# Order of the loads and statistics at the front, and the last four token tiles as one batch

### What does this kernel compute?

```python
def _wkv(time_decay, time_first, k, v):      # B=8, T=256, C=512
    w = -jnp.exp(time_decay)
    u = time_first
    def step(carry, kv_t):
        aa, bb, pp = carry
        kt, vt = kv_t
        ww = u + kt
        q = jnp.maximum(pp, ww)
        e1 = jnp.exp(pp - q)
        e2 = jnp.exp(ww - q)
        y_t = (e1 * aa + e2 * vt) / (e1 * bb + e2)
        ww2 = pp + w
        q2 = jnp.maximum(ww2, kt)
        e1b = jnp.exp(ww2 - q2)
        e2b = jnp.exp(kt - q2)
        return (e1b * aa + e2b * vt, e1b * bb + e2b, q2), y_t
    ...

def ffn(hidden_states, gate_w, w1, b1, w2, b2):  # E=8, D=512, DFF=2048
    x = hidden_states.reshape(-1, d)
    router_logits = x @ gate_w.T
    _, sel = jax.lax.top_k(router_logits.sum(axis=0), 2)
    rw = jax.nn.softmax(router_logits[:, sel], axis=1)
    h = jax.nn.gelu(jnp.einsum('nd,kdf->knf', x, w1[sel]) + b1[sel][:, None, :])
    y = jnp.einsum('knf,kfd->knd', h, w2[sel]) + b2[sel][:, None, :]
    return jnp.einsum('nk,knd->nd', rw, y)

x = x + _wkv(time_decay, time_first, layernorm(x), ctx_2048)
x = x + ffn(layernorm(x), gate_w, w1, b1, w2, b2)
```

### What does the change do?

The context of group 0 is now loaded ahead of group 1 of x. The statistics of tiles 4 to 7 move from ahead of the loop into step 1, between the first product with the values and the first scan; tiles 8 and 9 are taken in step 2, 10 and 11 in step 3, and 12 to 15 as before in steps 4 to 7. The norms of group 1 on GpSimd come together in step 2, and the split of the gate weights moves to step 4. At the other end tiles 12 to 15 leave the loop: their y is transposed together in step 18, their residuals are summed together in step 19, their four squares and one Ln and one Exp for all four stand behind step 20 on ScalarE, their norms are done by VectorE instead of GpSimd, and their transposes use four banks. All four router products come behind the transposes, and one reduction makes the logits of all four. Tiles 0 to 11 keep their lags.

```diff
@@ -46,6 +46,7 @@
...
 LAG_LOGIT = 11
+FIRST_STATS = {1: (4, 5, 6, 7), 2: (8, 9), 3: (10, 11)}
 U_MAX = 78.0
...
@@ -171,6 +172,7 @@
...
         junk = arena_s[:, 2 * C:3 * C]
+        x2last = arena_t[:, TU:TU + GB * C].rearrange("p (t c) -> p t c", t=GB)
 
...
@@ -193,6 +195,7 @@
...
         psM = ps[:, 7, :]
+        psL = [ps[:, 5, :], ps[:, 6, :], ps[:, 4, :], ps[:, 0, :]]
         psA = [ps[:, n, :] for n in range(FT)]
...
@@ -291,7 +294,8 @@
...
         assert LAG_TURN_Y >= LAG_RATIO + CT - 1
-        STEPS = TILES + LAG_LOGIT
+        LAST = TILES - GB
+        STEPS = LAST + LAG_LOGIT
 
...
@@ -300,6 +304,10 @@
...
             return s - lag if 0 <= s - lag < TILES else None
+
+        def early(s, lag):
+
+            return s - lag if 0 <= s - lag < LAST else None
 
...
@@ -345,11 +353,19 @@
...
                 sp.dma_start(xa[:, t, :], x_v[:, t, :]).then_inc(d_x0[t], 16)
-            for g in range(NG):
-                if g + 1 < NG:
-                    sp.dma_start(xa[:, (g + 1) * GB:(g + 2) * GB, :],
-                                 x_v[:, (g + 1) * GB:(g + 2) * GB, :]).then_inc(d_x[g], 16)
+            def load_x(g):
+                sp.dma_start(xa[:, g * GB:(g + 1) * GB, :], x_v[:, g * GB:(g + 1) * GB, :]).then_inc(d_x[g - 1], 16)
+
+            def load_v(g):
                 sp.dma_start(vn[:, g * GB:(g + 1) * GB, :], v_v[:, g * GB:(g + 1) * GB, :]).then_inc(d_v[g], 16)
+
+            load_v(0)
+            load_x(1)
+            load_x(2)
+            load_v(1)
+            load_x(3)
+            load_v(2)
+            load_v(3)
 
...
@@ -444,27 +460,33 @@
...
 
...
+            def split_gate():
+                pool.wait_ge(c_g3, 1)
+                nc.gpsimd.tensor_copy(g3[:, :, 0, :], gT[:, :, :]).then_inc(c_g3, 1)
...
 
...
                     ratio(at(s, LAG_RATIO))
-                if at(s, LAG_NORM) is not None:
-                    second_norm(at(s, LAG_NORM))
+                if early(s, LAG_NORM) is not None:
+                    second_norm(early(s, LAG_NORM))
                 g, j = s // GB + 1, s % GB
-                if g < NG and j < 3:
+                if g == 1 and j == 2:
+                    for t in range(GB, 2 * GB - 1):
+                        first_norm(t)
+                if 1 < g < NG and j < 3:
                     first_norm(g * GB + j)
...
                     denominator(at(s, LAG_STATES))
+                if s == GB:
+                    split_gate()
 
...
@@ -514,6 +536,25 @@
...
                 nc.scalar.activation(ek[:, j, :], psK[j % 2], ACT.Exp, bias=u_minus_c[:, j:j + 1]).then_inc(keys_ready, 1)
+
+            def last_variances():
+
+                for t in range(LAST, TILES):
+                    act.wait_ge(nm_ready, t + 1)
+                    act.wait_ge(sq_done, t)
+                    nc.scalar.activation(junk, xa[:, t, :], ACT.Square,
+                                         bias=nm[:, t:t + 1], accum_out=ssq[:, t:t + 1]).then_inc(sq_done, 1)
+                act.wait_ge(sq_done, TILES)
+                nc.scalar.activation(lnv2[:, LAST:TILES], ssq[:, LAST:TILES], ACT.Ln,
+                                     bias=eps[:, 0:1], scale=1.0 / C).then_inc(lnv2_done, 1)
+                act.wait_ge(lnv2_done, LAST + 1)
+                nc.scalar.activation(rs2[:, LAST:TILES], lnv2[:, LAST:TILES], ACT.Exp,
+                                     scale=-0.5).then_inc(rs2_ready, 1)
+
+            def last_high(t):
+                act.wait_ge(x2T_ready, t + 1)
+                nc.scalar.activation(xh[:, :, t * P:(t + 1) * P], psL[t - LAST].rearrange("p (k n) -> p k n", k=CT),
+                                     ACT.Copy, scale=X_SCALE).then_inc(xh_ready, 1)
 
...
@@ -554,10 +595,9 @@
...
             nc.scalar.activation(ebonus[:, :], bonus[:, :], ACT.Exp).then_inc(c_bonus, 1)
-            first_rstd(1)
             for s in range(STEPS):
-                if at(s, LAG_HIGH) is not None:
-                    high(at(s, LAG_HIGH))
+                if early(s, LAG_HIGH) is not None:
+                    high(early(s, LAG_HIGH))
                 if at(s, 0) is not None:
...
@@ -567,9 +607,15 @@
...
                     variance_and_inverse(None, TILES - 1)
-                    variance_and_inverse(at(s, LAG_RESIDUAL), None)
+                    variance_and_inverse(early(s, LAG_RESIDUAL), None)
                 else:
-                    variance_and_inverse(at(s, LAG_RESIDUAL), at(s, LAG_INVERSE))
+                    variance_and_inverse(early(s, LAG_RESIDUAL), at(s, LAG_INVERSE))
+                if s == 1:
+                    first_rstd(1)
+                if s == LAST + LAG_NORM:
+                    last_variances()
+            for t in range(LAST, TILES):
+                last_high(t)
 
...
@@ -705,6 +751,30 @@
...
 
+            def last_residuals():
+
+                for t in range(LAST, TILES):
+                    residual(t)
+                    minus_second_mean(t)
+
+            def last_norms():
+                dve.wait_ge(rs2_ready, LAST + 1)
+                for t in range(LAST, TILES):
+                    nc.vector.tensor_scalar(x2last[:, t - LAST, :], xa[:, t, :], nm[:, t:t + 1], rs2[:, t:t + 1],
+                                            ALU.add, ALU.mult).then_inc(x2n_ready, 1)
+
+            def last_low(t):
+                dve.wait_ge(xh_ready, t + 1)
+                nc.vector.scalar_tensor_tensor(xl[:, :, t * P:(t + 1) * P],
+                                               psL[t - LAST].rearrange("p (k n) -> p k n", k=CT), X_SCALE,
+                                               xh[:, :, t * P:(t + 1) * P], ALU.mult, ALU.subtract).then_inc(xl_ready, 1)
+
+            def last_logits():
+                dve.wait_ge(lg_mm, TILES)
+                nc.vector.tensor_reduce(logits[:, LAST:TILES, :],
+                                        psM[:, 0:GB * 3 * E].rearrange("p (t s e) -> p t e s", t=GB, s=3), AX_X,
+                                        ALU.add).then_inc(lg_done, 1)
+
             for t in range(GB):
...
@@ -724,17 +794,9 @@
...
 
-            dve.wait_ge(d_x[0], 16)
-            for t in range(GB, 2 * GB):
-                statistics(t)
-            for t in range(GB, 2 * GB):
-                aggregate(t)
-
             dve.wait_ge(c_pool, 6 + E)
...
             for j in range(CT):
-                if j == 1:
-                    minus_mean(1)
                 nc.vector.tensor_scalar(decay[:, j, :], mask[:, :], dcol[:, j:j + 1], None, ALU.mult).then_inc(c_dve, 1)
...
@@ -745,12 +807,13 @@
...
                     minus_mean(s // GB + 1)
-                n = s + 2 * GB
-                if n < TILES:
-                    dve.wait_ge(d_x[n // GB - 1], 16)
-                    statistics(n)
-
-                t, u = at(s, LAG_RESIDUAL), at(s, LAG_STATES)
+                new = FIRST_STATS.get(s, (s + 2 * GB,) if GB <= s < TILES - 2 * GB else ())
+                if s > 1:
+                    for n in new:
+                        dve.wait_ge(d_x[n // GB - 1], 16)
+                        statistics(n)
+
+                t, u = early(s, LAG_RESIDUAL), at(s, LAG_STATES)
                 if t is not None:
...
@@ -759,14 +822,26 @@
...
                     terms(u)
-                if n < TILES:
+                if s == 1:
+                    for n in new:
+                        dve.wait_ge(d_x[n // GB - 1], 16)
+                        statistics(n)
+                for n in new:
                     aggregate(n)
-                if at(s, LAG_LOW) is not None:
-                    low(at(s, LAG_LOW))
+                if s == 2:
+                    minus_mean(1)
+                if s == LAST + LAG_RESIDUAL:
+                    last_residuals()
+                if early(s, LAG_LOW) is not None:
+                    low(early(s, LAG_LOW))
                 if u is not None:
                     states(u)
-                if at(s, LAG_LOGIT) is not None:
-                    logit(at(s, LAG_LOGIT))
+                if early(s, LAG_LOGIT) is not None:
+                    logit(early(s, LAG_LOGIT))
+            last_norms()
+            for t in range(LAST, TILES):
+                last_low(t)
+            last_logits()
 
...
@@ -1030,12 +1105,22 @@
...
 
+            def last_turn_x(t):
+                pe.wait_ge(x2n_ready, t + 1)
+                if t < LAST + 2:
+                    pe.wait_ge(xl_ready, t - 1)
+                for k in range(CT):
+                    last = nc.tensor.transpose(psL[t - LAST][:, k * P:(k + 1) * P], x2last[:, t - LAST, k * P:(k + 1) * P],
+                                               ident[:, :])
+                last.then_inc(x2T_ready, 1)
+
             def router(t):
                 pe.wait_ge(xl_ready, t + 1)
-                wait(pe, lg_done, t)
+                wait(pe, lg_done, min(t, LAST))
+                col = max(t - LAST, 0) * 3 * E
                 for n, part in enumerate((xh, xl)):
                     for k in range(CT):
```

(39 more changed lines are left out.)

### What does the profiler show before the change?

The page is one execution under the profiler, slowest core; times in us unless marked ns, Lnnn a source line. Parts: engine busy times, 40 slices in busy tenths (PEclk is TensorE's granted clock), DMA queues, the critical chain, the costliest instruction groups (busy, mean ns, idle before and its releaser), DMA issues.

```text
span 809.6 us, 10485 instructions
## 1 busy us (share of the span) xinstructions
PE 734.3 (91%) x3513; PEld 356.1 (44%) x3513; DVE 412.7 (51%) x649; ACT 296.3 (37%) x459; POOL 170.0 (21%) x147
## 2 busy tenths in 40 slices
PE   3345469879999999999999999999999999999998
PEld 2335454334444444444444444444444444444443
DVE  6999968876355324542455235522552255223222
ACT  4556664342224322332234222422242224222220
POOL 2689940989840000000000000000000000000000
PEclk9565769989999999999999999999999999999999
DMA  9200005102000200030003000300030000000112
GB/s 323 96 2 0 1 1 182 52 3 101 1 1 4 101 0 1 0 104 0 0 0 104 0 0 0 104 0 0 0 104 0 0 0 1 0 1 7 47 52 104
DMA packets 17095, 30.27 MB, mean 37 GB/s; under 512 B 800, under 2 KB 2984, under 8 KB 17072
## 3 DMA queue, kind: packets, MB, share of 16 engines
q1 hardware_dynamic: 16896, 29.89, 10.6%
q10 hardware_dynamic: 176, 0.09, 0.0%
HBM read 25.78 MB, written 4.19 MB: 37 GB/s over the span
## 4 chain that ended last, share of the span: by engine, by line
PE 78%; DVE 8%; POOL 6%; issue 3%; DMA 2%; ACT 1%; SPq 0%; DVEq 0%; POOLq 0%
PE ps L1134 13%; PE ps L1136 13%; PE ps L1135 13%; PE ps L1093 12%; PE ps L1092 12%; PE ps L1091 12%; POOL arena_s L434 3%; DVE arena_v L955 2%; POOL arena_t L419 2%; POOL arena_y L428 1%; DMA xa<-in_x_dram 1%; DVE arena_t L675 1%; DVE arena_t L683 1%; POOL arena_y L440 1%; DVE bn L643 1%
## 5 line engine op out<-in xcount | busy, mean ns | idle before, releaser
L612 ACT ACTIVATE arena_t<-ps,bias,gsc 128x512 f32<-128x512 f32 x128 | 99.0, 774 | 339.0 <-PE ps L1093 339.0
L955 DVE SCALAR_TENSOR_TENSOR arena_v<-arena_t,scale,arena_v 128x512 f16<-128x512 f32 x128 | 108.3, 855 | 196.4 <-ACT arena_v L616 196.4
L1134 PE MATMUL ps<-arena_y,arena_v 128*128 128x512 f16 x512 | 195.0, 381 | 9.8 <-DVE xa L972 8.1
L1135 PE MATMUL ps<-arena_y,arena_v 128*128 128x512 f16 x512 | 194.8, 381 | 0.0
L1136 PE MATMUL ps<-arena_y,arena_v 128*128 128x512 f16 x512 | 194.8, 380 | 0.0
L1093 PE MATMUL ps<-xh,arena_y 128*128 (+1 forms) x496 | 188.0, 379 | 0.0
L1092 PE MATMUL ps<-xl,arena_y 128*128 (+1 forms) x496 | 188.0, 379 | 0.0
L1091 PE MATMUL ps<-xh,arena_y 128*128 (+1 forms) x496 | 188.0, 379 | 0.0
L972 DVE SCALAR_TENSOR_TENSOR xa<-ps,rwd,xa 128x512 f32<-128x512 f32 x128 | 95.1, 749 | 164.7 <-PE ps L1136 163.6
L616 ACT ACTIVATE arena_v<-arena_t,scale 128x512 f16<-128x512 f32 x128 | 92.4, 722 | 7.5 <-DVE scale L841 1.3
L1134 PEld LDWEIGHTS ps<-arena_y,arena_v 128*128 128x128 f16 (+1 forms) x512 | 50.2, 98 | 71.9 <-DVE xa L972 6.9
(11 more groups left out here) (131 smaller groups left out, 541.7 us busy)
## 6 DMA issues: line engine op xcount, KB each, us to landing
stage<-in_L_ffn_w_dram SPq DMA_DIRECT2D x15, 1024.0 KB, 5.2
arena_v<-in_ctx_dram SPq DMA_DIRECT2D x4, 1024.0 KB, 13.9
out_dram<-xa SPq DMA_DIRECT2D x16, 256.0 KB, 2.0
xa<-in_x_dram SPq DMA_DIRECT2D x3, 1024.0 KB, 11.9
xa<-in_x_dram SPq DMA_DIRECT2D x4, 256.0 KB, 3.6
stage<-in_L_ffn_w_dram SPq DMA_DIRECT2D x4, 256.0 KB, 3.6
arena_t<-in_L_ffn_b_dram SPq DMA_DIRECT2D x2, 256.0 KB, 7.0
b1rows<-in_L_ffn_b_dram ACTq DMA_DIRECT2D x1, 64.0 KB
```

The lines of the kernel that those rows point to most:

```text
L612: nc.scalar.activation(g32[:, f, :], psA[f], ACT.Gelu_apprx_tanh, scale=gsc[:, par, f:f + 1], bias=bias[:, par, f:f + 1]).then_inc(g_ready, 1)
L955: nc.vector.scalar_tensor_tensor(hl[:, bass.ds(n, 1), f, :].rearrange("p a t -> p (a t)"), g32[:, f, :], scale[:, par, HID:HID + 1], hh[:, ...
L1134: nc.tensor.matmul(psB[t], hid_h, w2h[:, par, f, :], start=(f == 0), stop=False)
L1135: nc.tensor.matmul(psB[t], hid_h, w2l[:, par, f, :], start=False, stop=False)
```

### How fast was the old version?

| what | value |
|---|---|
| median of three runs | 811.68 us |
| span of the profiled execution | 809.6 us |
| busy share PE, DVE, ACT, POOL over the span | 91%, 51%, 37%, 21% |
| DVE busy from 20 to 100 us, in four stretches of 20 us | 20.00, 19.93, 20.00, 20.00 us |
| POOL busy in the same stretches | 12.61, 17.55, 20.00, 20.00 us |
| ACT busy in the same stretches | 10.29, 11.58, 12.95, 13.59 us |
| granted TensorE clock in them and in 100 to 120 us | 0.52, 0.63, 0.57, 0.81, 0.67 |
| mean of one: residual L690, low half L699 (DVE) | 677, 684 ns |
| mean of one: mean L695, logits L705 (DVE) | 154, 175 ns |
| mean of one: high half L544, square L524 and its read-out (ACT) | 593, 719 and 196 ns |
| mean of one: Ln L532, Exp L539 of the second variance (ACT) | 291, 198 ns |

### Did it help?

Run time went up by 0.88%.

The changed kernel takes 818.88 us (median of four runs, 817.99 to 819.22) beside 811.70 us before (four runs, 811.15 to 811.95). The ratio is 1.0088, with a 95% interval of 1.0074 to 1.0102: 7.2 us slower. The profiled execution spans 817.3 us. Before, 689.3 us of the span lay behind the start of the total matmul (809.6 - 120.30); after, it is 817.3 - 128.05 = 689.3 us as well. So the whole loss arises ahead of that matmul.

A forecast was written before the change was run, and what follows sets the result against it. VectorE and GpSimd pace the kernel up to the router's total, TensorE behind it, unchanged; so only the total matmul's start (120.30 us) counts. 811.7 + 6.0 (tail) - 0.5 (front), a little less for faster transposes: 816.8 us, range 813.3 to 819.4.

The forecast's parts named there:

- the front: Before the last ratio: VectorE's idle time and the earlier context tile gain about 0.5 us, GpSimd's moved work perhaps taking some.
- the tail: From the last ratio (106.57) to the total matmul: batching the last four tiles ends at 126.6, 6 us later.
- the wait of the logits of tile 7: VectorE after the last ratio: waits for tile 7's router product behind four y tiles (about 3.6 us); residuals from about 110.9.
- The other side: First scan 2 us earlier, all kept by GpSimd, and batch overlapping like single tiles: 809.8 us; chance of faster 0.09.
- the allowance for faster transposes: Last four transposes on TensorE, about 3.5 us between two speeds; a little less, 0.4 us off the sum, if faster.

### Why was the prediction right, and which step was not?

**The direction and the size.** The forecast was 816.8 us, range 813.3 to 819.4, with a chance of 0.84 for slower. Measured are 818.88 us: inside the range, in its upper part. The forecast increase was 5.1 us, the measured one 7.2 us.

**The main cause.** The kernel became slower because the last four tiles run as one batch: with the batch alone and the front as before it took 817.75 us beside 811.56 us, 6.2 of the 7.2 us. The largest part of that is a wait which the forecast had named. VectorE, in the order of the program, takes the four last residuals ahead of the low half (float16 rest) of tile 9; that low half frees the bank for the transpose of tile 11, and the high half of tile 11 stands ahead of the four squares on ScalarE. This is shown. In the changed kernel TensorE idled 3.43 us for that low half, and the squares began at 117.49 us, 4.7 us after the first of them could have. With this one order swapped and nothing else, the kernel took 815.43 us instead of 818.88, and the total over the tokens came 3.8 us earlier. With the squares instead put ahead of that high half, it took 816.39 us. Nearly half of the 7.2 us is a wait that two swapped calls make and take away.

**The rest of the tail.** The forecast held the batch itself to blame as well, since four squares and four transposes stand behind one another. This held behind the last square: 7.85 us from there to the total for 5.64 us before. It did not hold ahead of it: with the order swapped, the last square came 9.55 us behind the last ratio, for 9.27 us before. There the four transposes of y in a row, which the forecast counted as part of the loss, still delayed the first residual (5.45 us behind the ratio for 2.69), but the batch made it up, with squares 0.9 us apart for 1.75 before. Of the 2.2 us behind the last square a full TensorE clock gives back 1.25 us: with 13 matmuls put in whose result nobody reads, the granted clock was 1.00 there, the 16 transposes took 2.03 us for 3.67 us at 0.50, and the kernel 813.92 us for 815.43. Before the change the granted clock was 0.64 on that way, so not all of the 1.25 us was lost by the change.

**The size of the tail, and luck in it.** The forecast said 6 us on the way from the last ratio to the total; its own terms, to a total at 126.6 us beside 120.30, add up to 6.3 us. Measured were 6.3 us in the trace (21.19 for 14.91 us), and 6.2 us with the tail of the change alone. That the terms hit the number is in part luck, for two errors of 0.9 us met. From the end of the last ratio to the first square the forecast had 10.3 us, measured were 9.5 (the wait of the logits of tile 7 was taken 0.5 us too long, the four residuals 0.3 us). From the first square to the total it had 9.7 us, measured were 10.6: the squares came 0.9 us apart and not 0.8, the transposes took 3.68 us and not 3.5, and the norm and the last tile's way a little longer too. The 0.4 us that the sum took off for transposes at the faster speed did not come: they ran at half the clock.

**The step that failed: the front.** The forecast took 0.5 us of gain there, for the earlier context and VectorE's idle time, "with GpSimd's moved norms and gate split taking perhaps some of it". The first scan did start 1.6 us earlier. But with the front alone the kernel took 812.26 us beside 811.56 us: a loss of 0.7 us. The term that was mis-sized is the gate split, five operations on 128x32 elements. Ahead of the loop they had taken 1.4 us; in step 4 they ran beside VectorE's scans and took 3.4 us, the ratio behind them was late, and VectorE idled 1.65 us at the first residual. With the split alone put back ahead of the loop, the kernel took 817.79 us for 818.88: it cost 1.1 us, more than the whole gain it was to be taken from. The forecast gain itself is not shown either. With the split put back the front was 0.4 us shorter in the trace than before the change, but the kernel was as fast as with the tail alone (817.79 and 817.75 us). The moved norms were not changed alone in any run.

**The other side.** The way by which the time would have been 809.8 us asked that the 2 us at the first scan be kept to the end of the front. They were not: VectorE had the same statistics to do a step or two later, and was busy 10.00 of 10 us from 20 to 30 and from 30 to 40 us.

The sum as measured: 3.45 us for the order of the low half, about 2.7 us for the rest of the batch (the tail alone cost 6.2 us, less 3.45), and 0.7 us for the front; this is 6.9 of the 7.2 us, and the rest is within the scatter of the runs. The forecast lay 2.1 us below the measured time: 1.2 us of that is the front (a gain of 0.5 forecast, a loss of 0.7 measured), 0.4 us the allowance for faster transposes, 0.3 us the tail rounded down from 6.3 us.

### What carries over to other kernels?

When work of several steps is pulled into one block, walk through each in-order engine and ask what small operation now stands behind the block, and which buffer that one frees: here a 0.7 us low half held a bank, a transpose, a high half and so the four squares. Ask also whether the engines are full there: before the change VectorE was busy 14.16 of the 20 us from 100 to 120 us and ScalarE 13.09, and there four tiles in overlap were shorter than four tiles stage by stage, even with the order mended and the clock full behind the last square (16.7 us from the last ratio to the total for 14.9). The Trainium skill bears on this on the page "Perfetto Trace Analysis", section "Optimizing Scalar/DVE Operations": grouping into larger operations can help if the engine is saturated, and where it is not but holds up other engines, breaking instructions up may let work be completed sooner. The trace agrees as far as the direction goes: TensorE stood 3.43 us for the low half behind the four residuals, and 3.30 us for the norms behind the four squares, though here it was mainly the order that was grouped, and only Ln, Exp and the last reduction became larger instructions.

Place the small operations of GpSimd where VectorE is not busy with scans or other operations on two inputs: there they took 0.21 to 0.25 us each, and beside scans up to 1.07 us.

### What did the runs show of the hardware?

- A GpSimd operation on 128x32 elements took 0.21 us (a cast) or 0.25 us (a subtraction) alone, 1.02 and 1.07 us beside a scan of VectorE, and ended within 0.04 us of the scan. The scan suffers too: one that started 1.05 us behind a 2.10 us ratio of GpSimd took 2.14 us for 1.20, and ended 1.09 us behind it.
- With the low half of tile 9 taken first, TensorE's clock outlived an idle stretch of 2.6 us (granted 1.00 from 113.2 to 115.8 us, without one matmul), and was at 0.50, the level of 1.2 GHz, in the stretch from 118.4 us, behind a time with only the short router products. In the changed kernel it fell within the longer wait for that low half (0.82 from 112 to 116 us, 0.50 from 116 us). With 13 products of 512 columns in the gaps it was at 1.00, that is 2.4 GHz, in both stretches (113.0 to 115.8 and 117.5 to 121.0 us), and they paid 1.5 us though nobody uses them.
- The landing of a 256 KB load moved the front by up to 1.2 us between profiles of kernels with the same first four loads, so that two executions are better compared from a row behind it than from the start of the span.
